# The bias of V moved out of the V eviction and into the output's bias

**Profile.** The page is one execution under the profiler, slowest core; times in us unless marked ns, Lnnn a source line. Parts: engine busy times, 40 slices in busy tenths (PEclk is TensorE's granted clock), DMA queues, the critical chain, the costliest instruction groups (busy, mean ns, idle before and its releaser), DMA issues.

```text
span 817.8 us, 17026 instructions
## 1 busy us (share of the span) xinstructions
PE 747.6 (91%) x6813; PEld 245.5 (30%) x6813; DVE 746.1 (91%) x893; ACT 647.1 (79%) x1246; POOL 170.4 (21%) x226
## 2 busy tenths in 40 slices
PE   2577877999999999999999999999999999999996
PEld 1344540132323232223232222222222222232343
DVE  7898979899999999999999999999999999999453
ACT  2466630389998999899989999999999999989862
POOL 4200014020422142114121512151215121510100
PEclk9699995599999999999999999999999999999997
DMA  5145430202020202020202020203020202020551
GB/s 152 44 132 172 154 130 26 40 16 54 18 56 16 56 17 55 19 54 18 56 17 56 17 55 18 55 18 57 16 56 17 56 17 56 21 52 17 124 151 39
DMA packets 53038, 44.92 MB, mean 55 GB/s; under 512 B 19920, under 2 KB 41824, under 8 KB 52960
## 3 DMA queue, kind: packets, MB, share of 16 engines
q1 hardware_dynamic: 52960, 43.84, 21.7%
HBM read 20.20 MB, written 23.58 MB: 54 GB/s over the span
## 4 chain that ended last, share of the span: by engine, by line
DVE 59%; PE 37%; issue 1%; ACT 1%; DMA 1%
DVE mx L690 47%; PE obank L1040 13%; PE mxbank L978 12%; PE bank L1007 3%; PE bank L1025 3%; PE mxbank L953 2%; DVE amax_h L614 2%; PE mxbank L955 1%; DVE late L576 1%; PE mxbank L1068 1%; PE bank L1022 1%; DVE v_all L594 1%; DVE stats L487 1%; DVE amax_h L623 1%; DVE probs L562 1%
## 5 line engine op out<-in xcount | busy, mean ns | idle before, releaser
L865 ACT ACTIVATE probs<-bank 128x512 f32<-128x512 f32 x1024 | 552.5, 599 | 70.6 <-PE bank L1007 57.7
L690 DVE TENSOR_REDUCE mx<-mxbank 128x1 f32<-128x1024 f32 x512 | 591.3, 1214 | 17.2 <-PE mxbank L978 17.1
L978 PE MATMUL mxbank<-kst,qst 48*128 48x512 bf16 x1024 | 318.7, 392 | 21.9 <-DVE mx L690 18.9
L1040 PE MATMUL obank<-probs,v_g 128*32 128x256 f32 x4096 | 321.4, 392 | 0.0
L1007 PE MATMUL bank<-qst,kst 51*128 51x512 bf16 x1024 | 317.6, 384 | 0.7 <-ACT probs L865 0.7
L1040 PEld LDWEIGHTS obank<-probs,v_g 128*32 128x32 f32 x4096 | 84.3, 108 | 196.4 <-issue 117.8
L978 PEld LDWEIGHTS mxbank<-kst,qst 48*128 48x128 bf16 x1024 | 57.2, 94 | 235.8 <-DVE mx L690 177.4
L1007 PEld LDWEIGHTS bank<-qst,kst 51*128 51x128 bf16 x1024 | 60.2, 94 | 26.9 <-ACT probs L865 25.3
L446 POOL TENSOR_TENSOR mrow<-mxT,zero 128x32 bf16<-128x32 f32 x32 | 8.1, 253 | 246.1 <-DVE mxT L698 246.1
L219 POOL TENSOR_TENSOR late<-h_all,amax_h 128x1408 f32<-128x1408 f32 x8 | 20.7, 2588 | 152.5 <-DVE amax_h L628 152.5
L412 POOL TENSOR_TENSOR late<-late 128x1408 f32<-128x1408 f32 x8 | 25.4, 3171 | 59.8 <-DVE late L226 59.8
(11 more groups left out here) (102 smaller groups left out, 457.5 us busy)
## 6 DMA issues: line engine op xcount, KB each, us to landing
stacks_dram<-qk_p SPq DMA_DIRECT2D x96, 128.0 KB
o_dram<-o_e SPq DMA_DIRECT2D x30, 256.0 KB, 2.1
qst<-stacks_dram SPq DMA_DIRECT2D x32, 192.0 KB, 3.8
kst<-stacks_dram SPq DMA_DIRECT2D x32, 192.0 KB, 4.5
x_all<-in_x SPq DMA_DIRECT2D x4, 512.0 KB, 5.6
out_y<-h_all SPq DMA_DIRECT2D x8, 256.0 KB, 3.8
rowmax_dram<-mrow SPq DMA_DIRECT2D x96, 8.0 KB
late<-o_dram SPq DMA_DIRECT2D x3, 512.0 KB, 5.3
```

The source lines that it names most:

```text
L690: nc.vector.tensor_reduce(mx[:, half, col:col + 1], mxbank[n % 2][:, :], AX_X, ALU.max).then_inc(max_read, 1)
L865: nc.scalar.activation(probs[:, slot(G, s), ORDER[j], :], bank[e % 3][:, :], ACT.Exp, scale=SCALE).then_inc(probs_ready, 1)
L978: m = nc.tensor.matmul(mxbank[n % 2][:, s * 512:(s + 1) * 512], qst[64 * p:64 * p + KROWS, par, half, i, t * P:(t + 1) * P], kst[64 * p:64 ...
L1040: m = nc.tensor.matmul(obank[32 * k:32 * k + 32, cols], v_g[:, par, st, k, :], probs[:, slot(G, s), k, cols], start=(st == 0 and part == 0 ...
```

**Old kernel.**

- median of three runs: 817.4 us (817.34 to 817.63)
- the profiled execution: 819.72 us, span 817.8 us
- busy, share of the span: PE 747.6 us (91%), DVE 746.1 us (91%), ACT 647.1 us (79%), POOL 170.4 us (21%)
- mean granted TensorE clock: 0.961
- V and its bias, L594 (DVE): 32 additions of 128x128 from 31.2 to 112.7 us, 280 ns each

**Task.**

```python
def fp4_linear(x, w):                      # both sides in blocks of 16: scaled, rounded to FP4, scaled back
    return jnp.einsum('bsk,nk->bsn', fp4_quant_dequant(x), fp4_quant_dequant(w))

xn = layernorm(x)
qkv = (xn @ W_qkv.T + b_qkv).reshape(B, T, H, 3 * hs)
q, k, v = qkv[..., :hs], qkv[..., hs:2 * hs], qkv[..., 2 * hs:]
att_prob = softmax(jnp.einsum('bthd,bshd->bhts', q, k) / math.sqrt(hs), axis=-1)
att_v = jnp.einsum('bhts,bshd->bthd', att_prob, v).reshape(B, T, C)
attention = att_v @ W_out.T + b_out
h = silu(fp4_linear(xn, w_gate)) * fp4_linear(xn, w_up)
out = x + attention + fp4_linear(h, w_down)
```

**Modification.** DVE's `values` goes; ACT moves V of a chunk out of `bank[2]` in one copy, without the bias, after `first_parts`. The weights of the softmax add up to one, so the bias of V adds `b_v @ W_out.T` to each token's output. That row is formed once: the bias is loaded as a column, POOL spreads it over 128 columns, PE multiplies it with `woutT` into `obank` at the end of its front part, and DVE adds the product to `bout_b` after the first `turn_maxima`. POOL's first `add_bias` and PE's first `weigh` wait for that.

```diff
         rstd = sb("rstd", [P, 5, TILES], F32)
         wqkvT = sb("wqkvT", [P, 3, P], F32)
         bqk = sb("bqk_sb", [P, 2], F32)
+        bv_c = sb("bv_c", [P, 1], F32)
         bv_b = sb("bv_b", [P, P], F32)
         bout_b = sb("bout_b", [P, P], F32)
         woutT = sb("woutT", [P, P], F32)
...
         xn_ready, xq_ready = sem("xn_ready"), sem("xq_ready")
         xnT_psum, xnT_ready, xqT_psum, xqT_ready = sem("xnT_psum"), sem("xnT_ready"), sem("xqT_psum"), sem("xqT_ready")
         qk_psum, v_psum, v_ready = sem("qk_psum"), sem("v_psum"), sem("v_ready")
+        bv_spread, bias_psum, bias_folded = sem("bv_spread"), sem("bias_psum"), sem("bias_folded")
         part1, rem1, part2, part3 = sem("part1"), sem("rem1"), sem("part2"), sem("part3")
         parts_out = [sem(f"parts_out{half}") for half in range(2)]
         gate_up_psum, silu_ready, gated = sem("gate_up_psum"), sem("silu_ready"), sem("gated")
...
                 sp.dma_start(x_all[:, i * Q:(i + 1) * Q, :], x_t[:, i * Q:(i + 1) * Q, :]).then_inc(x_in[1], 16)
             sp.dma_start(wqkvT[:, :, :], wqkv).then_inc(b_in, 16)
             sp.dma_start(bqk[:, :], bqk_in).then_inc(b_in, 16)
-            sp.dma_start(bv_b[:, :], bv_in.to_broadcast([P, P])).then_inc(b_in, 16)
+            sp.dma_start(bv_c[:, :], bv_in.rearrange("o p -> p o")).then_inc(b_in, 16)
             sp.dma_start(bout_b[:, :], bout.to_broadcast([P, P])).then_inc(b_in, 16)
 
             sp.dma_start(woutT[:, :], wout).then_inc(wout_in, 16)
...
             nc.gpsimd.tensor_copy(spread[:, :].rearrange("p (k r) -> p k r", r=32),
                                   ident[:, :].rearrange("p (k r) -> p k r", r=32)[:, :, HS:HS + 1].to_broadcast([P, HG, 32])).then_inc(spread_ok, 1)
             pool.wait_ge(b_in, 64)
+            nc.gpsimd.tensor_copy(bv_b[:, :], bv_c[:, :].to_broadcast([P, P])).then_inc(bv_spread, 1)
 
             def scale_h(c):
 
...
                             HB).then_inc(hq_ready, 1)
 
             def add_bias(G):
+                if G == 0:
+                    pool.wait_ge(bias_folded, 1)
                 xs = x_all[:, G * 2:G * 2 + 2, :]
                 nc.gpsimd.tensor_tensor(xs, xs, bout_b[:, :].unsqueeze(1).to_broadcast([P, 2, P]),
                                         ALU.add).then_inc(bias_added, 1)
...
 
             scale_h(0)
             pool.wait_ge(vg_zero, 1)
-            pool.wait_ge(v_ready, CHUNKS * CT)
+            pool.wait_ge(v_ready, CHUNKS)
             group_values(0, 0)
             round_h(0)
             restore_h(0)
...
                     dve.wait_ge(part2, c * 2 + qk + 1)
                     nc.vector.tensor_tensor(qk_p[:, c % 2, qk, 2, :], qk_r[:, qk, :], qk_p[:, c % 2, qk, 1, :],
                                             ALU.subtract).then_inc(part3, 1)
-
-            def values(c):
-
-                b, half = c // 2, c % 2
-                dve.wait_ge(v_psum, (c + 1) * CT)
-                for k in range(CT):
-                    dst = v_all[:, b * GB:(b + 1) * GB, half * CT + k, :, 0:HS]
-                    src = bank[2][:, k * P:(k + 1) * P]
-                    nc.vector.tensor_tensor(dst, src.rearrange("p (g h d) -> p g h d", g=GB, d=HS),
-                                            bv_b[:, :].rearrange("p (g h d) -> p g h d", g=GB, d=HS),
-                                            ALU.add).then_inc(v_ready, 1)
 
             def gate(c, k):
 
...
                     offset_x(c + 1)
                     round_x(c + 1)
                     remainders(c + 1)
-                    values(c + 1)
                     restore_x(c + 1)
                 if c == -1:
                     inverse_deviations(later, 1)
...
                 rounding_share(-1, i)
             maxima(0, 0, 4, 16)
             turn_maxima(0, 0)
+
+            dve.wait_ge(bias_psum, 1)
+            nc.vector.tensor_tensor(bout_b[:, :], obank[:, 0:P], bout_b[:, :], ALU.add).then_inc(bias_folded, 1)
             maxima(0, 1, 0, 2 * (LEAD - BT))
             for G in range(GROUPS):
                 group(G, G % 2, G == 0, G == GROUPS - 1)
...
                     nc.scalar.activation(qk_p[:, c % 2, qk, 0, :], (bank[1], obank)[qk][:, :], ACT.Identity,
                                          bias=bqk[:, qk:qk + 1]).then_inc(part1, 1)
 
+            def values(c):
+
+                b, half = c // 2, c % 2
+                act.wait_ge(v_psum, (c + 1) * CT)
+                dst = v_all[:, b * GB:(b + 1) * GB, half * CT:(half + 1) * CT, :, 0:HS]
+                src = bank[2][:, :].rearrange("p (k g h d) -> p g k h d", g=GB, h=HG, d=HS)
+                nc.scalar.activation(dst, src, ACT.Copy).then_inc(v_ready, 1)
+
             def second_part(c, qk):
 
                 act.wait_ge(rem1, c * 2 + qk + 1)
...
             xn_turned(0)
             act.wait_ge(b_in, 64)
             first_parts(0)
+            values(0)
             normalised(1)
             deviations(slice(8, TILES), 1)
             weights_turned()
...
                 gate(c, 1)
                 if c + 1 < CHUNKS:
                     first_parts(c + 1)
+                    values(c + 1)
                 if c + 2 < CHUNKS:
                     normalised(c + 2)
                 gate(c, 2)
...
             def turn_xq(c):
 
                 pe.wait_ge(xq_ready, c + 1)
-                pe.wait_ge(v_ready, (c + 1) * CT)
+                pe.wait_ge(v_ready, c + 1)
                 for k in range(CT):
                     m = nc.tensor.transpose(bank[2][:, k * P:(k + 1) * P], xq[:, c % 2, k * P:(k + 1) * P], ident[:, :])
                 m.then_inc(xqT_psum, 1)
...
                 if c + 1 < CHUNKS:
                     qkv(c + 1)
                 gate_up(c, (2, 3))
+
+            def fold_bias():
+
+                pe.wait_ge(bv_spread, 1)
+                pe.wait_ge(wout_in, 16 * (1 + HG))
+                pe.wait_ge(rem1, 2 * CHUNKS)
+                nc.tensor.matmul(obank[:, 0:P], bv_b[:, :], woutT[:, :], start=True, stop=True).then_inc(bias_psum, 1)
+
+            fold_bias()
 
             def row_scores(G, par, half, step, parts=range(4)):
 
...
                 if part == 0:
                     if s == 0:
                         pe.wait_ge(vg_ready, G + 1)
+                    if G == 0 and s == 0:
+                        pe.wait_ge(bias_folded, 1)
                     if st == 0:
                         wait(pe, o_evac, G * 2 + half)
                     pe.wait_ge(probs_ready, G * ENTRIES + (entry(s, HG - 1) + 1))
```

**Effect.** Faster: a run takes 1.1% less time than it did.

The changed kernel takes 808.68 us (median of four runs, 808.18 to 809.35) against 817.37 us before: a ratio of 0.9888 with a 95% interval of 0.9876 to 0.9901.

The account below looks back on a forecast made before the run. The prediction took a loop through DVE, PE and ACT to bound the front part. From 817.4 us it took 6.3 for V and added 0.3 for the fold and 0.4 for ACT: 811.8 us, range 809.5 to 814.5.

Parts of the forecast that it names:

- V's time on DVE lies on the loop: Front part: DVE's four bias additions to V, 0.79 us directly ahead of PE's awaited product, leave eight chunks, saving 6.3 us.
- the half-clock spells of PE only shift the time by a microsecond either way: Front part: PE's half-clock spells, like the main loop of some 660 us, can shift by a microsecond either way.
- ACT gives back 0 to 1 us: Front part: ACT's added copy, about 0.6 us per chunk, mostly fits its waits; at most 0.1 us per chunk is lost.
- the fold costs 0.2 to 0.4 us: Among DVE's maxima: one DVE addition of 128x128 with its waits costs about 0.2 to 0.4 us, counted whole.
- everything else should only start earlier: Behind the fold of the bias: everything is unchanged and should only start earlier; no size was given.
- the copy's scattered write: ACT's copy into v_all takes over 1.6 us, chunks grow some 0.3 us, total about 820 us; chance of slower 0.04.

**Why the prediction was wrong: right direction, too small a gain.**

The main cause of the measured 8.7 us is the 0.79 us that DVE no longer spends on V ahead of the chunk's turning in each of eight chunks. The front part is a loop: DVE rounds a chunk, PE turns it, ACT copies it, PE forms gate and up, and DVE starts on the next. About 6.4 us come straight off this loop. Another 3.4 us come because two half-clock spells are gone, stretches in which PE runs at 1.2 in place of 2.4 GHz (granted clock 0.50): they vanish when PE waits less for the rounded chunk. 0.85 us are lost to a wait on stores. With ACT's copy of V left in place and four idle additions put back on DVE in that spot, the kernel took 818.29 us beside 818.45 us for the kernel before, a ratio of 1.0 (0.9991 to 1.0009).

The front part of the two traces adds up as follows, to the first row maximum (122.61 to 113.92 us):

| | us |
|---|---|
| DVE's V out of eight chunks, 0.79 to 0.80 each | -6.4 |
| two half-clock spells of PE gone, 1.69 each | -3.4 |
| the first half-clock spell, in the first of the seven chunk periods, longer in this trace (see the end of this section) | +0.3 |
| one wait on stores of q and k | +0.85 |
| an earlier start | -0.1 |
| sum | -8.7 |

- **That V's time on DVE lies on the loop, 8 x 0.79 = 6.3 us: right.** A chunk without a spell or a wait on stores went from 10.78 to 9.98 us.
- **That the half-clock spells of PE only shift the time by a microsecond either way: wrong, and this is the step that failed.** The prediction took them for noise, though each had a price in the trace of before: the chunks over 68 and 102 us took 12.47 us in place of 10.78, with gate's pairs at 1.38 us in place of 0.76. In each chunk of the kernel before PE waited 1.82 us for DVE's rounding. The change shortened that wait to 1.03 us, and both spells were gone, 2 x 1.69 = 3.4 us. That the spells hang on PE's idle time was shown without touching DVE: with five idle transposes of PE in the old kernel's wait, which left 1.27 us of it, both spells vanished and the time fell to 814.8 us, a ratio of 0.9953 (0.994 to 0.9967). The Trainium skill, in "TensorE: Matmul & The Clock Gate", section "A second HAM failure mode: psum-queue depth-cycling", says that frequent short idle times between groups of products can make the clock swing between its two levels. By that rule, the trace agrees: the clock fell in a loop whose longest wait was 1.82 us. Whether the length of that one wait alone decides was not tried: the transposes shorten it and give PE more work at once.
- **That ACT gives back 0 to 1 us, 0.4 in the sum: it gave back nothing.** Its copy took the estimated 0.60 us, and the first of the two waits that the prediction named took all of it up: the wait ahead of the last silu went from 0.69 us to none. The other wait, for the turned chunk, went from 0.98 to 0.18 us because the chunk comes 0.8 us earlier, and not through the copy: with the copy in place and the four additions put back on DVE it was 0.97 us. With 0.18 us left, a copy some tenths longer would have shown; that is an estimate, and none was run.
- **That the fold costs 0.2 to 0.4 us: about right at its place, and too small to time.** DVE's addition is 0.17 us of the chain. In the changed kernel's trace DVE's wait for PE soon behind it is 0.14 us shorter than before (1.47 against 1.61), but the fold is not what shortens it: with the fold and V still on DVE the wait is 1.61 us again, and that stretch of the chain is 0.2 us longer. That kernel took 818.17 us beside 818.45, a ratio of 0.9999 (0.999 to 1.0008).
- **That everything else should only start earlier: not quite.** With faster chunks ACT once wanted to overwrite a buffer of q and k that the queue had not yet stored, and waited 2.14 us, of which 0.85 us reached the loop. The prediction did not have this term. The chain of the changed kernel shows why the stores were late:

```profile
52.90 4.22 DMA stacks_dram<-qk_p
...
57.20 0.35 SPq L283
...
65.16 0.57 SPq L277
65.78 4.93 DMA stacks_dram<-qk_p
```

  The queue stood still for 4.22 us until the first batch's stores had landed, issued the first load (L283), and only then went on with the next batch's stores (L277), each 0.57 us to issue. With that load moved behind the third batch's stores, the wait was gone and the chunk took 9.98 us like its neighbours; the total, 807.86 us, a ratio of 0.9872 (0.9858 to 0.9885), is not clearly apart from the changed kernel's 0.9888.
- **That the copy's scattered write could take over 1.6 us and make the kernel slower:** it took 0.60 us, the same as a copy into a plain tile.

The sum of 811.8 us was thus 3.1 us too high: 3.4 us for the spells, 0.4 for ACT and 0.3 for the fold, which is too small to time, less the 0.85 us for the stores; the rest is the first spell, the start and rounding.

What stays open is the first half-clock spell of the front part. Before the change the granted clock fell at about 24.2 us, behind an idle time of PE of 1.93 us and within the next of 2.02 us, and rose again at about 38 us. The first of the seven chunk periods was 12.45 us long after the change, 12.91 before, and 11.29 with the load moved, at mean clocks of 0.73, 0.77 and 0.81; nothing was tried on it. The kernels of 12.45 and 11.29 us are the same up to that point, so over a microsecond of it is scatter between executions, and the 0.3 us in the table can't be put down to the change. Open too is why only some chunks had a spell at the same wait of 1.82 us; with the bias folded and V still on DVE the second one came at 114 us and not at 102.

**What to carry to other kernels.**

When a change shortens a loop through several engines, look for what else in the loop depends on the waits: here two spells at half clock vanished with PE's shorter wait, and they brought half as much again as the work removed. Price such spells from the trace of before (a chunk with one against a chunk without) and ask whether the change shortens PE's waits in that loop, instead of writing them off as noise. A loop that turns faster also comes sooner to buffers that a queue has still to empty, so check the queue's own order against the new pace.

**What the runs showed of the hardware.**

Idle work on PE made the kernel faster: five transposes of 128x128 per chunk, with results that nobody reads, raised PE's busy time per chunk from 8.70 to 9.25 us and took 3.65 us off the whole, since both half-clock spells vanished. An ACT copy of 128x512 from PSUM into runs of eight values took 0.60 us, as long as the copy of the same size into consecutive values, whereas DVE had needed 0.79 us for the same values in four additions.
